# A new order of TensorE's matmuls in the steps of an attention layer

## What was changed

In one step TensorE's order was: score pair 0, maxima 0, score pair 1, maxima 1, early fill, maxima 2, value matmuls, late fill, maxima 3. It becomes: score pair 0, maxima 0, maxima 1, score pair 1, maxima 2, early fill, value matmuls, late fill, maxima 3. Where the early fill is absent (steps 2 and 7 of most groups), only the score pair and maxima 1 change places. The programs of the other engines are the same.

```diff
                 for q, kt in steps:
                     ahead = maxes(q, kt)
-                    for c in range(2):
-                        if q >= 0:
-                            scores(q, kt, c)
-                        for m in ahead[c:c + 1]:
-                            max_scores(m)
-                    fill((q, kt, 0))
+                    if q >= 0:
+                        scores(q, kt, 0)
+                    for m in ahead[0:2]:
+                        max_scores(m)
+                    if q >= 0:
+                        scores(q, kt, 1)
                     for m in ahead[2:3]:
                         max_scores(m)
+                    fill((q, kt, 0))
                     if kt >= 1 and q >= 0:
                         weigh_values(q, kt - 1)
                     elif q >= 1:
```

## The computation

```python
def _L0_xattn_ref(x, context, w_qkv, w_proj, b_proj):
    ...
    k = jnp.concatenate([extra_k, k], axis=2)      # 1024 keys
    v = jnp.concatenate([extra_v, v], axis=2)
    attn = jnp.einsum('bhnd,bhmd->bhnm', q * scale, k)
    attn = jax.nn.softmax(attn, axis=-1)
    out = jnp.einsum('bhnm,bhmd->bhnd', attn, v)
    ...
    return out @ w_proj.T + b_proj
x = x + jnp.tanh(g_xattn[0]) * _L0_xattn_ref(_layernorm(x, axis=-1), ctx_2048, ...)
```

## Baseline

| what | value |
|---|---|
| median of three runs | 2056.9 us (2053.74 to 2070.22) |
| profiled execution's own time, its span | 2059.87 us, 2058.2 us |
| TensorE busy from 100 to 550 us | 408.4 of 450 us |
| VectorE busy there | 334.5 of 450 us |
| ScalarE busy there | 293.7 of 450 us |
| granted TensorE clock there | 0.98 to 1.00 |

### Profiler output for the unedited kernel

The page is one execution under the profiler, slowest core; times in us unless marked ns, Lnnn a source line. Parts: engine busy times, 40 slices in busy tenths (PEclk is TensorE's granted clock), DMA queues, the critical chain, the costliest instruction groups (busy, mean ns, idle before and its releaser), DMA issues. The chain is left out here.

```text
span 2058.2 us, 27842 instructions
## 1 busy us (share of the span) xinstructions
PE 1794.1 (87%) x9504; PEld 1125.6 (55%) x9504; DVE 1174.3 (57%) x2825; ACT 1112.4 (54%) x2328; POOL 435.1 (21%) x429
## 2 busy tenths in 40 slices
PE   6899998998997599999999999999870699999993
PEld 3455554554543244444444444454360699999993
DVE  4767777776782455545564556445534355555553
ACT  2366665666665255544554455455513477766771
POOL 3010210110101000000000000000013677777761
PEclk8699999999999799999999999999975799999997
DMA  2000000000000400000000000000035566666644
GB/s 92 1 21 1 11 11 1 2 20 1 0 1 1 149 0 1 21 1 0 1 21 1 1 0 21 1 1 1 1 124 176 176 208 213 208 205 208 206 136 136
DMA packets 112109, 122.42 MB, mean 59 GB/s; under 512 B 9249, under 2 KB 105889, under 8 KB 111969
## 3 DMA queue, kind: packets, MB, share of 16 engines
q1 hardware_dynamic: 104944, 107.76, 16.7%
q0 software_dynamic: 3744, 10.49, 1.4%
q10 hardware_dynamic: 3280, 2.40, 0.4%
HBM read 101.63 MB, written 18.99 MB: 59 GB/s over the span
## 5 line engine op out<-in xcount | busy, mean ns | idle before, releaser
L613 DVE TENSOR_REDUCE l_tile_max<-psum 128x1 f32<-128x512 f32 x512 | 343.9, 690 | 114.7 <-PE psum L333 113.3
L474 ACT ACTIVATE l_probs<-psum 128x1024 f32<-128x1024 f32 x256 | 248.2, 1022 | 104.1 <-PE psum L348 99.9
L333 PE MATMUL psum<-l_kT,l_qT 128*128 128x512 f32 x512 | 245.8, 485 | 37.8 <-DVE l_tile_max L613 33.5
L1848 POOL TENSOR_TENSOR moe_w_lo<-moe_w,moe_w_hi 128x512 fp32r<-128x512 f32 x184 | 241.5, 1313 | 116.3 <-ACT moe_w_hi L1766 115.6
L1190 DVE TENSOR_REDUCE l_row_max<-psum 128x2 f32<-128x1024 f32 x128 | 156.5, 1223 | 162.5 <-PE psum L942 162.2
L1102 ACT ACTIVATE l_null_p<-l_s_null,l_neg_max 128x1 f32<-128x1 f32 x256 | 73.8, 288 | 278.9 <-DVE l_neg_max L1192 278.9
L1726 PE MATMUL psum<-moe_xs_hi,moe_w_hi 128*128 128x256 f32 x736 | 210.9, 287 | 1.4 <-DVE moe_xs_lo L1804 1.4
L1726 PE MATMUL psum<-moe_xs_lo,moe_w_hi 128*128 128x256 f32 x736 | 208.9, 284 | 0.0
L1726 PE MATMUL psum<-moe_xs_hi,moe_w_lo 128*128 128x256 f32 x736 | 208.9, 284 | 0.0
L1829 DVE TENSOR_TENSOR psum<-psum,moe_gate 128x256 f32<-128x256 f32 x184 | 79.4, 432 | 165.0 <-ACT moe_gate L1784 165.0
L333 PEld LDWEIGHTS psum<-l_kT,l_qT 128*128 128x128 f32 x512 | 100.9, 197 | 129.7 <-DVE l_tile_max L613 109.6
(11 more groups left out here) (245 smaller groups left out, 3234.7 us busy)
## 6 DMA issues: line engine op xcount, KB each, us to landing
moe_w<-in_moe_w SPq DMA_DIRECT2D x276, 256.0 KB, 4.3
moe_sorted_x<-moe_zeros SPq DMA_DIRECT2D x1, 6256.0 KB, 20.5
moe_xs<-moe_sorted_x SPq DMA_DIRECT2D x23, 272.0 KB
l_ctxT<-in_ctxT SPq DMA_DIRECT2D x4, 1024.0 KB, 5.5
x_resid<-in_x SPq DMA_DIRECT2D x4, 512.0 KB, 10.8
l_raw<-in_ctx SPq DMA_DIRECT2D x4, 512.0 KB, 3.6
l_v_raw<-in_ctx SPq DMA_DIRECT2D x4, 512.0 KB, 3.5
l_wk<-in_wkv SPq DMA_DIRECT2D x1, 2048.0 KB, 16.3
```

What stands on the lines that cost most here:

```text
L333: nc.tensor.matmul(bank(4 + m % 2), qT[:, q % SLOTS, h, t * P:(t + 1) * P], kT[:, q % SLOTS, h // 2, half * BANK:(half + 1) * BANK], start ...
L474: nc.scalar.activation(probs[:, n % PT_RING], wide(2 * (n % 2)), ACT.Exp, scale=SCALE).then_inc(exp_done, 1)
L613: nc.vector.reduce_max(tile_max[:, q % 2, t, h, half:half + 1], bank(4 + m % 2), AX_X).then_inc(max_read, 1)
L1848: nc.gpsimd.tensor_tensor(w13_lo[:, k % SPLITS], w13[:, slot_k, :, cols], w13_hi[:, k % SPLITS].bitcast(F32), ALU.subtract).then_inc(w13_s ...
```

## Expected

The prediction took TensorE to bound the first layer's steps. A loss of 96 x 0.37 = 35 us on 2056.9 gave a forecast of 2092 us, range 2066 to 2112, with 0.76 for slower by over 1%.

## On the chip

Change in run time: +1.7%.

The changed kernel takes 2095.18 us (median of six, 2082.3 to 2098.43), against 2056.85 us (median of six, 2053.74 to 2070.22). The ratio is 1.0174, 95% interval [1.0153, 1.0195]: 38 us slower. It lies in the forecast range and 3 us above the forecast.

The account below looks back on a forecast made before the run.

Parts of the forecast that it names:

- The sum: First layer's steps: 96 of 128 lose 0.37 us each, the middle of 0.28 to 0.45; 35 us on 2056.9.
- Steps without an early fill, counted as even: In two of eight steps, the score pair before the third maxima matmul replaces its wait; no net loss or gain.
- The wait in a clean step, put at 0.28 us: TensorE stands from 208.58 to about 208.86 ahead of the second maxima matmul, 0.28 us, the second score pair behind it.
- The step that failed: 0.45 us where VectorE is late: Where VectorE's other work precedes the read, the score pair runs behind the already existing wait, losing 0.45 us a step.
- The other side: Score pair covers the third maxima matmul's wait; existing waits halve, 13 us, to 2044 us; faster by over 1%: 0.06.
- little can be won back: All waits of the maxima matmuls for VectorE were only 27.3 us before, which limits any gain.

## Afterwards

### Why the prediction was right

**The main cause.** The change makes the kernel 38 us slower (2056.85 to 2095.18 us, ratio 1.0174 [1.0153, 1.0195]) because it puts the first and second of a step's four maxima matmuls next to each other. The second writes the bank that VectorE is still reading for the last step's fourth. That read ends about 0.53 + 0.69 us after the fourth matmul's start, and the second one came 0.06 us behind it, 1.28 us in all; the new order leaves about 1.03 us of work in between, so TensorE stands for 0.25 us, with the second score pair behind the waiting matmul. The number that shows it: when VectorE's reads were cut from 512 columns to 256 and 128 (0.69, 0.42 and 0.29 us), the new order's loss against the old one with the same reads fell from 0.36 to 0.10 and 0.01 us in the median step that has an early fill (a few small matmuls for another phase) and in which VectorE was on time, and from 38 to 19.5 and 14.2 us in the whole kernel.

The Trainium skill ("VectorE: DVE Perf Modes", section on the TRN2 errata) gives (N + 151) / 0.96 ns for an fp32 tensor_tensor add; applied to these reductions, another operation and read from PSUM, that is an estimate of 691, 424 and 291 ns, and the trace agrees (690, 422 and 290). That the matmuls themselves stay in program order, and only weight loads are pulled ahead, is in the Trainium skill, "TensorE: Matmul & The Clock Gate", section on what each phase is for; the trace agrees, since the score pair starts 0.33 us after the waiting maxima matmul in the clean step and not in front of it.

**The sum.** It had 0.37 us in each of 96 steps with an early fill, 35 us. Compared from one fourth maxima matmul to the next, 89 such steps lost 32.8 us, 0.37 each. The count was six too high: with the first one, 90 of the 117 steps that make maxima have an early fill. That the mean fits is in part luck: it is made of 70 steps at 0.34 us in which VectorE was on time, and of 19 at 0.47 us in which it was late, and most of the late ones lost next to nothing and a few very much, as told below. All steps together lost 33.4 of the 36.1 us by which the two profiled runs differ. The rest (5.3 us won ahead of them, 8.0 lost behind) is not in the sum, and its cause is open. The sum's 0.28 to 0.45 us a step would give 2084 to 2100 us; the wider range, 2066 to 2112 us, was worked out from no row.

**Steps without an early fill, counted as even.** The 27 of them lost 0.6 us together. In all of them the third maxima matmul was bound by its read before, in one after: there the score pair covers its wait, as argued. The 14 in which VectorE was on time lost 0.2 us together; the other 13 range from 0.34 us won to 1.22 us lost.

**The wait in a clean step, put at 0.28 us.** It was 0.25 us of standing and about 0.10 us that had no term, because the score pair follows a waiting matmul after 0.33 us and not after 0.24: its weight load begins only with it. Together 0.35 (3.49 to 3.84 us a step).

**The step that failed: 0.45 us where VectorE is late.** Late means that VectorE's other work goes ahead of the read, so that the second maxima matmul waited already before the change. The forecast had the second score pair run behind an unchanged wait there, at 0.45 us a step. Of the 19 such steps with a fill, 11 lost at most 0.04 us. In these VectorE's read began 0.43 to 0.45 us earlier than before: with the fill behind it, the third maxima matmul comes earlier, and so does the other work that VectorE does after the third and ahead of the fourth maximum. With the fill put back in front, so that only the second maxima matmul had moved, the reads of these 11 were as late as before, nine of the 11 lost 0.45 to 0.48 us, and the kernel took 2106.05 us. The two moves don't add up: the late fill alone took 2079.37 us.

**What I had not seen.** Three of the 19 lost 2.0 to 2.2 us each, where ScalarE and VectorE pass the feed-forward units to and fro ahead of the read. One of them on TensorE's timeline, first before, then after:

```profile
313.77 0.50 PE L333 MATMUL psum<-l_kT,l_qT 128*128 128x512 f32 x1 [1.47 <-DVE l_tile_max L613]
314.11 0.60 PE L371 MATMUL psum<-ident,l_k_stack 128*128 128x128 f32 x4
...
314.87 1.06 PE L363 MATMUL psum<-l_probs,l_v_ones 128*32 128x512 f32 x8
```

```profile
317.83 0.40 PE L333 MATMUL psum<-l_kT,l_qT 128*128 128x512 f32 x1
320.16 0.50 PE L333 MATMUL psum<-l_kT,l_qT 128*128 128x512 f32 x1 [1.93 <-DVE l_tile_max L614]
320.50 0.63 PE L348 MATMUL psum<-l_qT,l_kT 128*128 128x512 f32 x2
320.96 0.58 PE L333 MATMUL psum<-l_kT,l_qT 128*128 128x512 f32 x1
321.35 1.05 PE L371 MATMUL psum<-ident,l_k_stack 128*128 128x128 f32 x4
322.33 1.94 PE L363 MATMUL psum<-l_probs,l_v_ones 128*32 128x512 f32 x8
```

The windows of that step before and after, and third, from the kernel after, of the step at the same place in a later batch element (columns: stretch, its length, busy time of TensorE, weight loads, VectorE, ScalarE, GpSimd, granted clock, DMA share, GB/s):

```profile
310.50:317.50 7.00, 5.53 (x30) 3.54 (x30) 3.30 (x5) 3.72 (x5) 0.00 (x0) 1.00 0.00 0
```

```profile
316.90:325.90 9.00, 7.07 (x29) 4.00 (x29) 3.32 (x5) 3.83 (x5) 0.00 (x0) 0.81 0.00 0
```

```profile
483.50:490.90 7.40, 5.48 (x29) 3.51 (x28) 3.33 (x5) 3.72 (x5) 0.00 (x0) 1.00 0.00 0
```

Before, the score pair ran ahead of a wait of 1.47 us and the clock stayed at 1.00, 2.4 GHz. After, TensorE stood 1.93 us, and right behind that the granted clock fell to half, 1.2 GHz, for a part of the step: the values took 1.94 us instead of 1.06 and the fill 1.05 instead of 0.60. The waiting matmul came 3.20 us after the last step's fourth in both kernels; all of this step's 2.04 us came after the wait. The later step tells the two parts of it apart: TensorE stood as long there (1.92 us), the clock stayed at 1.00, and the loss was 0.46 us, the score pair alone. By that difference about 1.6 of the 2.04 us go with the clock. The nine steps in which either kernel shows a granted clock under 1.00 hold 9.6 of the 33.4 us. The clock is not all of what stays when the reads are cut to 128 columns: only two steps show it there, with 4.0 of 14.8 us. What makes the rest was not tried.

**The other side.** The case for a faster kernel was that the score pair would cover existing waits and halve them. It does cover some (the third matmul was bound by its read in 36 of 116 steps before and in 11 after), but the second was bound in 32 and is now in 115. The forecast also held that little can be won back, since these matmuls waited only 27.3 us for VectorE from 100 to 700 us. That figure is all idle time before them, 24.6 of it put down to VectorE, and the column misses short waits: with reads of 256 columns the old order's steps took 500.4 us instead of 529.4.

### What to carry to other kernels

With two buffers, what counts is the work between a buffer's write and the next write of the same buffer, not whether work of every kind stands somewhere in between. Add up, for each write, the time to the start of the read, the read, and the release, and compare it with the time that the order of the writer leaves; here 1.28 us against 1.03 lost 0.35 us in a clean step. Leave some room beyond that: with reads of 256 columns the bank was free after about 0.54 + 0.42 + 0.06 = 1.02 us, and the order still lost 0.10 us in the median on-time step, where the weights were not loaded ahead. Of the three new orders tried here, all of which put two of these writes next to each other, none was as fast as the one that spread them.

### What was not expected of the hardware

A maxima matmul whose weight load begins only with it has its follower later: behind a waiting second maxima matmul the score pair starts 0.34 us later in the median of 115 steps, against 0.23 to 0.24 us where the load ran ahead. This goes with the late load and not with the wait alone: a step's fourth maxima matmul is never bound by its read, its load too begins with it, and its follower starts 0.34 us behind it in the median of 116 steps. A wait of TensorE of 1.93 us was followed by half the granted clock, where a wait of 1.92 us in the same step of a later batch element was not.
